# Attention gate laid out channel by token and multiplied into the transposed attention output; output projection issued one step later

**Profiler page.** One profiled execution on the slowest core, in us unless ns is written; L12 is line 12 of the kernel. 1 busy time (PEld: TensorE's weight loads), 2 busy tenths in 40 slices (PEclk: granted clock), 3 DMA queues, 4 the chain that ended last, 5 costly groups with the idle time before them and its releaser, 6 DMA issues.

```text
span 345.8 us, 5679 instructions
## 1 busy us (share of the span) xinstructions
PE 271.2 (78%) x1621; PEld 195.7 (57%) x1621; DVE 223.0 (64%) x792; ACT 172.4 (50%) x511; POOL 153.2 (44%) x161
## 2 busy tenths in 40 slices
PE   2497879999999999740069999999940199999994
PEld 1164546666666667430048888888740146777754
DVE  3989869999898998840045456665522785875233
ACT  3356748777777876430025434334300367656740
POOL 3222131867677686677500555555751632231000
PEclk9879989999999999955569999999985579999999
DMA  7979745333433311011140443233113533111112
GB/s 230 240 190 212 218 137 146 115 113 126 162 128 107 117 40 34 31 50 55 47 117 30 141 129 126 83 120 115 48 38 125 180 97 109 40 30 30 33 30 61
DMA packets 41323, 36.15 MB, mean 105 GB/s; under 512 B 3457, under 2 KB 37010, under 8 KB 41293
## 3 DMA queue, kind: packets, MB, share of 16 engines
q1 hardware_dynamic: 33740, 27.11, 27.5%
q0 software_dynamic: 3328, 6.59, 5.6%
q10 hardware_dynamic: 4224, 2.10, 2.0%
HBM read 20.16 MB, written 15.99 MB: 105 GB/s over the span
## 4 chain that ended last, share of the span: by engine, by line
PE 62%; DVE 13%; issue 8%; DMA 6%; POOL 6%; ACT 2%; SPq 1%; POOLq 0%; DVEq 0%; ACTq 0%
PE ps L1228 9%; PE ps L1240 9%; PE ps L1281 9%; PE ps L1273 9%; PE ps L1073 5%; POOL slots L442 3%; PE ps L1123 3%; PE ps L1206 3%; DMA xs<-slots 2%; PE ps L1067 2%; PE ps L1156 2%; DVE qab L885 2%; PE ps L1082 2%; PE ps L1083 2%; DMA ac<-pairs 1%
## 5 line engine op out<-in xcount | busy, mean ns | idle before, releaser
L442 POOL DMA_INDIRECT slots<-xa,row_u x64 | 64.5, 1007 | 28.4 <-issue 15.1
L492 POOL DMA_INDIRECT pairs<-ys,slot_tok x40 | 41.2, 1031 | 49.0 <-issue 29.7
L615 ACT ACTIVATE hid<-ps,bcol 128x384 f32<-128x384 f32 x64 | 30.4, 525 | 63.9 <-PE ps L1228 63.5
L1240 PEld LDWEIGHTS ps<-w,hid 128*128 128x128 f32 x320 | 39.7, 192 | 2.3 <-issue 1.0
L1240 PE MATMUL ps<-w,hid 128*128 128x128 f32 x320 | 40.0, 275 | 0.7 <-issue 0.7
L1228 PE MATMUL ps<-xeT,w 128*128 128x256 f32 (+1 forms) x128 | 39.9, 441 | 0.4 <-DVE xeT L932 0.4
L1281 PEld LDWEIGHTS ps<-f,hid 128*128 128x128 f32 x256 | 31.0, 192 | 10.4 <-ACT hid L645 6.4
L1273 PE MATMUL ps<-hT,f 128*128 128x512 f32 x64 | 34.2, 640 | 1.5 <-ACT hT L633 1.5
L1281 PE MATMUL ps<-f,hid 128*128 128x128 f32 x256 | 32.9, 278 | 0.8 <-ACT hid L645 0.8
L645 ACT ACTIVATE hid<-ps,vec 128x512 f32<-128x512 f32 x32 | 21.9, 684 | 22.8 <-PE ps L1273 22.8
L918 DVE TENSOR_SCALAR xs<-xs 128x128 f32<-128x128 f32 x40 | 8.7, 294 | 32.9 <-DMA xs<-slots 32.9
(11 more groups left out here) (159 smaller groups left out, 594.5 us busy)
## 6 DMA issues: line engine op xcount, KB each, us to landing
w<-in_w SPq DMA_DIRECT2D x16, 256.0 KB, 4.4
pairs<-res SPq DMA_DIRECT2D x8, 512.0 KB, 4.1
ac<-pairs SPq DMA_DIRECT2D x8, 512.0 KB, 3.9
slots<-empty SPq DMA_DIRECT2D x8, 330.0 KB, 7.5
xs<-slots SPq DMA_DIRECT2D x8, 330.0 KB, 4.1
x<-in_x SPq DMA_DIRECT2D x4, 512.0 KB, 6.7
out<-res ACTq DMA_DIRECT2D x8, 256.0 KB, 2.2
rows<-mod_rows SPq DMA_DIRECT2D x14, 128.0 KB, 3.3
```

The lines of the kernel that those rows point to most:

```text
L442: pool.indirect_dma_start(slot_d[:, :], bass.IndirectOffsetOnAxis(row_u[:, t, k:k + 1], 0), xa[:, t, :], None, bounds_check=SLOTS - 1, oob ...
L492: pool.indirect_dma_start(pair_d[:, :], bass.IndirectOffsetOnAxis(slot_tok[q][:, t:t + 1], 0), ys[q][:, t, :], None, bounds_check=TOPK * T ...
L615: act.activation(hid[:, q, k, a:b], ps[:, 2 + 2 * (k % 2) + i, 0:b - a], ACT.Gelu, bias=bcol[:, q, k:k + 1]).then_inc(gelu_ok, 1)
L1240: ins = pe.matmul(ps[:, 6 + i, at:at + P], hid[:, q, k, P * t:P * t + P], w2[:, q, k, :], start=(k == 0), stop=(k == HB - 1))
```

**Old kernel.**

- median of 3 runs: 347.9 us
- the profiled execution's own time: 347.6 us
- its span: 345.8 us
- busy, share of the span: TensorE 78%, VectorE 64%, ScalarE 50%, GpSimd 44%
- chain that ended last: TensorE 62%, VectorE 13%, issue 8%, DMA 6%, GpSimd 6%
- busy in 75 to 90 us: TensorE 14.49, VectorE 13.71, ScalarE 11.86, GpSimd 10.87 us of 15
- granted clock in 75 to 90 us: 1.00
- busy in 30 to 45 us: TensorE 12.29, VectorE 11.64, ScalarE 10.62, GpSimd 3.31 us of 15; DMA share 0.81
- gnum on VectorE, oT on ScalarE, one each: 0.41, 0.39 us

**Computes.**

```python
h = layernorm(x) * (1 + ca) + sa                  # per batch
y = rmsnorm(h, norm1_scale)
q = phi(rope(heads(y @ Wq + bq)));  k = phi(rope(heads(y @ Wk + bk)))
v = heads(y @ Wv + bv);             g = heads(sigmoid(y @ Wg + bg))
# chunks of 64 tokens, S and Z carried from chunk to chunk
S = S + einsum('bhtd,bhte->bhde', k, v);  Z = Z + k.sum(axis=2)
num = einsum('bhtd,bhde->bhte', q, S);    den = einsum('bhtd,bhd->bht', q, Z) + 1e-6
out = g * (num / den)
x1 = h + out.reshape(b, t, c) @ Wo + bo
# then: rmsnorm(x1, norm2_scale), router logits, top 2, slots, expert networks
```

**Patch.** Four things are done together. The gate's projection is computed transposed (`gT_ps`, channels on the partitions, tokens along the row), with its bias given to ScalarE's tanh. VectorE no longer makes `gnum`; it makes `o` as numerator times `rden`, and the gate is multiplied in when the transposed `o` is taken out of PSUM into `oT`, now on VectorE (before, ScalarE copied it). The transposed `o` has its own place in bank 0 instead of `tr_ps`. The output projection of a batch goes from the end of TensorE's step to the next step, behind the transposition of `hn` and the second kv product, and VectorE's `x1` goes with it; ScalarE takes the squares of `h` ahead of those of `x1`. Cut from the diff are the constants, the tensors' and semaphores' declarations and the packing of the biases.

```diff
@@ -263,8 +265,10 @@
         kk_ps = ps[:, 0, 0:TPB * C].rearrange("p (t n) -> p t n", t=TPB)
-        vg_ps = ps[:, 1, :].rearrange("p (t n) -> p t n", t=TPB)
+        oT_ps = ps[:, 0, SEQ:2 * SEQ]
+        vv_ps = ps[:, 1, 0:TPB * C].rearrange("p (t n) -> p t n", t=TPB)
+        gT_ps = ps[:, 1, SEQ:2 * SEQ]
         q_ps = ps[:, 2, :]
         hnT_ps = ps[:, 3, 0:SEQ]
         tr_ps = ps[:, 3, SEQ:2 * SEQ]
...
@@ -551,6 +555,15 @@
                     act.activation(xa[:, tiles_of(g), TH], ldiff[:, 0:TPB * GROUPS[g][1]], ACT.Tanh, scale=0.5).then_inc(tanh_ok, 1)
                 if live(key, 2):
                     act.activation(qexp[:, :], qa[:, :], ACT.Exp).then_inc(qexp_ok, 1)
+                if live(key, 0):
+
+                    act.wait_ge(h_ok, s + 1)
+                    wait(act, r1_ok, s - 1)
+                    wait(act, ms1_ok, s)
+                    for t in range(TPB):
+                        ins = act.activation(junk[:, t, :], h[:, j, t, :], ACT.Square, scale=float(C) ** -0.5,
+                                             accum_out=ms1[:, q, t:t + 1])
+                    ins.then_inc(ms1_ok, 1)
                 if live(key, 3):
 
                     act.wait_ge(x1_ok, s - 2)
...
@@ -560,23 +573,14 @@
                         ins = act.activation(junk2[:, t, :], x1_row(s - 3, t), ACT.Square, scale=float(C) ** -0.5,
                                              accum_out=ms2[:, tile:tile + 1])
                     ins.then_inc(ms2_ok, 1)
-                if live(key, 0):
-
-                    act.wait_ge(h_ok, s + 1)
-                    wait(act, r1_ok, s - 1)
-                    wait(act, ms1_ok, s)
-                    for t in range(TPB):
-                        ins = act.activation(junk[:, t, :], h[:, j, t, :], ACT.Square, scale=float(C) ** -0.5,
-                                             accum_out=ms1[:, q, t:t + 1])
-                    ins.then_inc(ms1_ok, 1)
                 if live(key, 1):
 
                     act.wait_ge(vg_mm, s)
                     wait(act, kvB_mm, s - 2)
                     if key == 1:
                         act.wait_ge(vone_ok, 1)
-                    act.activation(vone[:, 1 - q, :, 1, 0:C], vg_ps[:, :, 0:C], ACT.Copy)
-                    act.activation(vone[0:CHUNK, 1 - q, :, 0, 0:C], vg_ps[0:CHUNK, :, 0:C], ACT.Copy).then_inc(v_ok, 1)
+                    act.activation(vone[:, 1 - q, :, 1, 0:C], vv_ps, ACT.Copy)
+                    act.activation(vone[0:CHUNK, 1 - q, :, 0, 0:C], vv_ps[0:CHUNK, :, :], ACT.Copy).then_inc(v_ok, 1)
 
                     act.wait_ge(ka_ok, s)
                     wait(act, kphi_ok, s - 1)
...
@@ -588,12 +592,10 @@
                     act.activation(xfT[:, :], tr_ps, ACT.Copy).then_inc(xfT_ok, 1)
                 if live(key, 1):
 
-                    wait(act, gnum_ok, s - 2)
-                    act.activation(gate[:, 1 - q, :, :], vg_ps[:, :, C:2 * C], ACT.Tanh, scale=0.5).then_inc(g_ok, 1)
-                if live(key, 2):
-                    act.wait_ge(o_tr, s - 1)
-                    wait(act, ao_mm, s - 3)
-                    act.activation(oT[:, q, :], tr_ps, ACT.Copy).then_inc(oT_ok, 1)
+                    wait(act, oT_ok, s - 2)
+                    if key == 1:
+                        act.wait_ge(bg_ok, 1)
+                    act.activation(gate[:, 1 - q, :], gT_ps, ACT.Tanh, scale=0.5, bias=bg_half[:, 0:1]).then_inc(g_ok, 1)
                 if live(key, 0):
                     act.wait_ge(r1_ok, s + 1)
                     wait(act, hn_tr, s)
...
@@ -828,6 +830,10 @@
                     dve.wait_ge(h_step, s + 1)
                     dve.tensor_tensor(h[:, j, :, :], h[:, j, :, :], rows[:, q, 0:C].unsqueeze(1).to_broadcast([P, TPB, C]),
                                       ALU.add).then_inc(h_ok, 1)
+                if live(key, 3):
+
+                    dve.wait_ge(ao_mm, s - 2)
+                    dve.tensor_tensor(xa[:, TPB * (s - 3):TPB * (s - 2), 0:C], ao_ps, h[:, (j + 1) % 4, :, :], ALU.add).then_inc(x1_ok, 1)
                 if key in (2, 3, 4):
                     norm_bias(key - 1)
                 if key == 0:
...
@@ -835,6 +841,7 @@
                     modulation()
                     dve.wait_ge(ld_const, 16)
                     dve.wait_ge(ld_vec, 16)
+                    dve.tensor_scalar(bg_half[:, :], vec[:, V_BG:V_BG + 1], 0.5, None, ALU.mult).then_inc(bg_ok, 1)
                 if live(key, 2):
                     dve.wait_ge(qexp_ok, s - 1)
                     wait(dve, num_mm, s - 3)
...
@@ -855,22 +862,18 @@
 
                     dve.wait_ge(num_mm, s - 1)
                     wait(dve, rden_ok, s - 2)
+                    wait(dve, o_ok, s - 2)
                     dve.tensor_scalar(den[:, :, :], num_ps[:, :, C:SW], 2.0, 2e-6, ALU.mult, ALU.add).then_inc(den_ok, 1)
-                    dve.wait_ge(g_ok, s - 1)
-                    wait(dve, o_ok, s - 2)
-                    dve.scalar_tensor_tensor(out=gnum[:, :, :], in0=gate[:, q, :, :], scalar=1.0, in1=num_ps[:, :, 0:C],
-                                             op0=ALU.add, op1=ALU.mult).then_inc(gnum_ok, 1)
                     dve.wait_ge(den_ok, s - 1)
                     dve.reciprocal(rden[:, :, :], den[:, :, :]).then_inc(rden_ok, 1)
                 if s - 4 in ENDS:
                     route_place(ENDS[s - 4])
                 if live(key, 2):
                     dve.wait_ge(rden_ok, s - 1)
-                    dve.wait_ge(gnum_ok, s - 1)
                     wait(dve, o_tr, s - 2)
-                    dve.tensor_tensor(o[:, :, :].rearrange("p t (g d) -> p (t g) d", d=DK),
-                                      gnum[:, :, :].rearrange("p t (g d) -> p (t g) d", d=DK),
-                                      rden[:, :, :].rearrange("p t g -> p (t g)").unsqueeze(2).to_broadcast([P, TPB * HEADS, DK]),
+                    dve.tensor_tensor(o[:, :, :].rearrange("p t (g d) -> p t g d", d=DK),
+                                      num_ps[:, :, 0:C].rearrange("p t (g d) -> p t g d", d=DK),
+                                      rden[:, :, :].unsqueeze(3).to_broadcast([P, TPB, HEADS, DK]),
                                       ALU.mult).then_inc(o_ok, 1)
                 if live(key, 1):
                     dve.wait_ge(krel_ok, s)
...
@@ -888,6 +891,12 @@
                     dve.wait_ge(qab_ok, s)
                     wait(dve, qrel_ok, s - 1)
                     dve.tensor_tensor(qa[:, :], qab[:, 0:SEQ], qab[:, SEQ:2 * SEQ], ALU.add).then_inc(qa_ok, 1)
+                if live(key, 2):
+                    dve.wait_ge(o_tr, s - 1)
+                    dve.wait_ge(g_ok, s - 1)
+                    wait(dve, ao_mm, s - 3)
+                    dve.scalar_tensor_tensor(out=oT[:, q, :], in0=gate[:, q, :], scalar=1.0, in1=oT_ps,
+                                             op0=ALU.add, op1=ALU.mult).then_inc(oT_ok, 1)
                 if s - 4 in ENDS:
                     route_slots(ENDS[s - 4])
                 if s - 3 in ENDS and live(key, 1):
...
@@ -898,10 +907,6 @@
                     wait(dve, num_mm, s - 1)
                     dve.tensor_tensor(state[:, 0:2, :], kv_ps[:, 0, :, :], mask,
                                       ALU.mult).then_inc(stateA_ok, 1)
-                if live(key, 2):
-
-                    dve.wait_ge(ao_mm, s - 1)
-                    dve.tensor_tensor(xa[:, TPB * (s - 2):TPB * (s - 1), 0:C], ao_ps, h[:, (j + 2) % 4, :, :], ALU.add).then_inc(x1_ok, 1)
                 if s - 3 in ENDS and not live(key, 1):
                     route_top(ENDS[s - 3])
                 if key in (0, 1, 2):
...
@@ -1086,7 +1091,6 @@
                 q = j % 2
                 if live(key, 0):
                     pe.wait_ge(hn_ok, s + 1)
-                    wait(pe, oT_ok, s - 1)
                     for t in range(TPB):
                         ins = pe.transpose(hnT_ps[:, P * t:P * t + P], hn[:, t, :], ident)
                     ins.then_inc(hn_tr, 1)
...
@@ -1096,6 +1100,21 @@
                     pe.wait_ge(v_ok, s)
                     wait(pe, stateB_ok, s - 1)
                     kv_second(1 - q).then_inc(kvB_mm, 1)
+                if live(key, 2):
+
+                    if key == 2:
+                        pe.wait_ge(modT_ok, 1)
+                        pe.wait_ge(ld_o, 16)
+                    pe.wait_ge(oT_ok, s - 1)
+                    wait(pe, x1_ok, s - 2)
+                    if s - 3 in ENDS and route_bank(ENDS[s - 3]) == 7:
+                        pe.wait_ge(raw_ok, ENDS[s - 3] + 1)
+                    if s - 4 in ENDS and route_bank(ENDS[s - 4]) == 7:
+                        pe.wait_ge(slot_ok, ENDS[s - 4] + 1)
+                    spread_bias(ao_ps, slice(B_O, B_O + C))
+                    for t in range(TPB):
+                        ins = pe.matmul(ao_ps[:, t, :], oT[:, q, P * t:P * t + P], wo[:, :], start=False, stop=(t == TPB - 1))
+                    ins.then_inc(ao_mm, 1)
                 if live(key, 0):
 
                     if key == 0:
...
```

(51 more changed lines are left out.)

**Predicted.** TensorE was taken to bound both alternating attention steps (14.49 us busy in 15). From 347.9 us, +1.0 for six pairs, -1.2 before 45 us and -0.3 at the end gave 347.4 us, range 344.6 to 350.3.

**Effect.** About level: a run takes 0.47% more time than it did.

The changed kernel takes 349.87 us (median of 20 runs, 347.33 to 352.91), beside 348.07 us of the kernel before (20 runs). The ratio is 1.0047, with a 95% interval of 1.003 to 1.0064: slower by about 1.6 us. The prediction was 347.4 us. The ratio leaves out one slow run, 352.91 us.

A forecast was written before the change was run, and what follows sets the result against it.

The forecast's parts named there:

- early gain: Before 45 us: VectorE's once-a-step wait for the output projection goes, taken as 1.2 us saved.
- The pair of steps in the steady attention: Attention, 55 to 140 us: long step 7.87 us, short 7.43, 15.30 a pair against 15.13; +1.0 us over six pairs.
- the stop that went: Long attention step: TensorE's stop of about 0.8 us, until VectorE has read the logits from the projection's bank, is removed.
- The projections were to grow: TensorE, each attention step: projections go from 1.51 to 1.71 us, less some 0.1 of bias: +0.1 us a step.
- At the end gnum leaves the last batches' chain: End of the attention: without the gnum pass the last batches' chain shortens, 0.3 us saved.
- The strongest way to the other side: Attention: VectorE falls behind in long steps, 0.4 us a pair, early gain swallowed; kernel ends at 350.0 us; slower given 0.30.
- VectorE's dependent row: Attention: VectorE, 13.7 us busy in 15, waits in one row (den, rden, o) and falls behind in long steps.
- the fills and loads: Start of the kernel: in the case for a slower kernel, these swallow the early gain; no size of their own.

**Why the prediction was wrong.**

The forecast was 347.4 us, a little faster than before; measured were 349.87 against 348.07 us. The range, 344.6 to 350.3, held the time; the direction was wrong.

The main cause that the runs show is outside the part that the prediction weighed. At the start of the dense network an addition on VectorE and one on GpSimd meet within 0.1 us and exclude each other. In the kernel before VectorE is first by 0.03 us, in the changed one GpSimd by 0.06 us, and VectorE's addition, which the first matmuls wait for, takes 1.75 instead of 0.69 us. With GpSimd's addition made to wait for VectorE's, the way from the experts' last store to the dense network's first `hT` (the transposed input of its first matmuls) took 15.03 us instead of 16.04 and 16.13. The kernel took 348.8 us, 1.0018 of the kernel before (0.9991 to 1.0044), where the change as it was had 1.0047 (1.003 to 1.0064) and, in a second measurement, 1.0077 (1.0043 to 1.011).

The ratios' intervals overlap, so it is the stretch that shows this clear of noise. Some of it comes back: from that `hT` to the end the two profiles of the changed kernel are 0.1 and 0.6 us shorter, at a granted clock of 0.58 and 0.70 instead of 0.55 and 0.53 in the first 7 us.

The later `hT` is about half of the loss. The profiled executions of the changed kernel are 1.7 and 2.0 us longer than those of the kernel before: 0.8 and 1.0 us lie in that stretch, 0.1 and 0.8 us in the attention up to its last scatter, 0.6 and 1.5 us in the experts' first matmuls, which ran at a lower granted clock, and 0.2 us more or 1.2 us less in the rest. That the addition is not everything is seen with the projection moved alone: there VectorE's addition is first, as before, and the kernel took 350.2 us all the same (1.0056, 1.0021 to 1.009).

That the attention gave nothing to set against this is the failed part of the forecast itself: its early gain of 1.2 us came out as 0.65 us in one profile and none in the other. A wait of GpSimd's for the squares of x1 stood in the way, before the change as well as after. With that one GpSimd instruction, the second norm's factor, moved behind `r`, the changed kernel took 343.3 us and the kernel before 345.0.

Point by point:

- **The pair of steps in the steady attention should take 15.30 us against 15.13: the sum held, by luck.** The mechanism was right: TensorE no longer waits for the logits and waits instead for `hn`, since x1's squares, GpSimd's factor, a scatter and `r` stand in one row. Measured were 15.26 us, with TensorE idle 0.84 us for `hn` (0.75 forecast). But the stop that went was 0.40 us and not 0.8 (TensorE's weight loads were idle for 0.83 us there, its matmuls were not). The projections were to grow from 1.51 to 1.71 us and took 1.52, since their eight passes of 128 columns took 0.14 us each and not 0.16. And the two steps missed to opposite sides: 8.10 us (7.87 forecast) and 7.16 (7.43). There are five such pairs between 62 and 138 us and not six, so they cost 0.7 us and not 1.0.
- **"Before 45 us VectorE waits for the projection once a step and that wait goes: I take 1.2 us": this step failed.** At the numerator matmul, which TensorE passes once in every step, the changed kernel was 0.3 us ahead in the first pair of profiles when it came to the fifth step (36.00 us against 36.32) and level in it (45.99 against 45.97). The same row that the prediction followed to `r` goes on to the last quarter's `rstd` (1.61 us), and VectorE's `nmr` waits for it, 2.63 us before and 3.55 after, which stops TensorE for 2.09 and 2.73 us. The chain of waits of the kernel before shows this, in a stretch that was read only for what the change removes. It was not a wait of the change's making: with the factor moved, the kernel before also gained 2.4 us. The projection moved alone has the same 3.55 us. When the steady pairs begin, near 62 us, the changed kernel is 0.65 us ahead in one profile and level in the other (61.73 and 62.47 us against 62.38 and 62.49), and the five pairs take 0.7 us back.
- **"At the end gnum leaves the last batches' chain: 0.3 us": failed.** From 145 us on the scatters stand one behind the other on GpSimd, the last ones every 1.27 us, in both kernels, so what comes sooner only waits. From the last numerator to the last scatter it is 25.0 and 24.9 us before, 25.1 and 25.1 after.
- **Everything behind the attention was taken as unchanged, without a reason given: failed.** The addition above is 0.9 us of the way to the first `hT` (16.04 and 16.13 us against 15.20 and 15.16). Besides, the experts' first matmuls took 0.6 and 1.5 us longer, at a granted clock of 0.79 and 0.65 over their first 7 us instead of 0.87 and 0.86; 7 us times that difference is 0.6 and 1.5 us. Whether the change has a part in this is open: with the factor moved, the kernel before had 0.72 and the changed one 0.84, so the clock does not go with the change alone.
- **The strongest way to the other side** was to be VectorE's dependent row. It did not set the pair of 15.26 us; with the wait for `hn` gone it did, at 15.02 us, where TensorE waits 0.22 us for `qphi` and 0.49 us for `hot`. The other half of that picture, the early gain swallowed at the start, came true by another cause than the fills and loads that it named.

Open is why GpSimd's addition is first in all four profiles that have the transposed gate and not the added wait, and second in all four of kernels with the gate as before. It starts 1.38 to 1.40 us after VectorE's first addition of this stage, as soon as its own transfer has landed, instead of 1.48 to 1.50; VectorE's third addition starts 1.45 us after its first in all of them. With the buffers within 64 bytes of their old addresses the order was that of the changed kernel.

**What to carry to other kernels.**

An engine that is half idle but works in program order ties together everything in its row: before moving the producer of one of its inputs back, list all that stands behind the instruction that waits for it, here `r` and `rstd`, and read the start of the phase by itself, where the row differs. Moving that one instruction took 2.4 us off the kernel before and 6.9 us off the changed one, where the change alone had cost 1.6. A lead is worth what is left of it on the engine that bounds the phase: 1.4 us at one of ScalarE's instructions were 0.3 us at TensorE's numerator. And where two engines meet on a shared resource within 0.1 us, the order is worth pinning with a wait: here it turned with an edit far away.

**What the hardware showed.**

- An addition of 128x512 float32 took 0.69 us on VectorE and 1.26 us on GpSimd where the two did not meet. Started 0.06 us behind GpSimd's it took 1.75 us on VectorE; started 0.03 us behind VectorE's it took 1.79 us on GpSimd. Who comes second pays, here from 0.5 to 1.1 us. VectorE's statistics, which read one tensor, ran beside GpSimd's addition and neither became longer (0.28 and 1.26 us).
- The same first matmuls of the experts, up to the first store, took 14.27 to 15.83 us over nine profiles. The order of these times is exactly that of the granted clock in their first 7 us, 0.87 down to 0.65. TensorE had done no work for about 20 us until the transpositions 1.7 us ahead of these matmuls, and the granted clock was 0.50 (1.2 GHz) before they began, in all of them; it rose to 1.00 (2.4 GHz) only while they ran. The Trainium skill, page "TensorE: Matmul & The Clock Gate", section "Part 1: The HAM clock gate (the "warmup" mystery)", says that the clock is set by how busy TensorE has recently been. The traces agree in this much: it rises only after the work has resumed.
- The same wait can cost differently from one execution to the next. TensorE stopped for 2.09 us in both profiles of the kernel before; in one the granted clock then fell to 0.50 and the next step took 9.08 us, in the other it stayed at 1.00 and the step took 7.95.
